# A recommendation kernel whose store is waited for on SyncE, with VectorE's rare-case test ahead of the last three groups

## The chip, the cores and the metric

The kernel runs on one core of a Trainium2 chip. The metric is the device time of one execution in microseconds (us), lower is better. A core has five engines: TensorE (PE; PEld is its weight load), VectorE (DVE), ScalarE (ACT), GpSimd (POOL) and SyncE (SP). Each has its own queue of instructions, taken in order, and they meet through semaphores. In profile rows a trailing q (POOLq, DVEq, SPq, PEldq) marks something that the engine's sequencer does alone, such as a branch, a wait or a DMA issue.

## The reference, cut to what matters

For 2048 rows with nine integer features and a price, three terms are added: a linear term, a factorization machine and a small dense network.

```python
feat[rows, off + idx] = 1.0                       # nine features of 19942, the last column price / 1000
logit_dense = feat @ w_dense + b_dense
logit_fm = 0.5 * sum(square(feat @ fm_v) - square(feat) @ square(fm_v), axis=1)
deep_in = concatenate([t[i] for t, i in zip(tables, ids)] + [price], axis=1)
h = relu(deep_in @ W1 + b1)                       # 256
h = relu(h @ W2 + b2)                             # 128
h = relu(h @ W3 + b3)                             # 64
return logit_dense + logit_fm + (h @ Wo + bo)[:, 0]
```

User and item numbers may be larger than their tables; the general rules for duplicate and out-of-range features have to hold for the seven small features too, though the data has all of these in range.

## The kernel before, in words

The 2048 rows are 16 tiles of 128. They are worked in nine groups: seven pairs of tiles (groups 0 to 6) and two single tiles (groups 7 and 8). LAST_PAIR is 6, GROUPS is 9, LONE is 2, EARLY_TILES is 14. The last three groups, called a, b and c in the code, are 6, 7 and 8, and their order on each engine is written out by hand.

SyncE (L311 to L317) issues four loads, waits for y_ready to reach 3, and issues the one store of the 2048 results from the tile y. It does not wait for that store. Its semaphore is out_done.

GpSimd (L320 to L353) makes a few constants and issues 32 indirect DMAs (L332), two for each tile, which fetch the user and item records. Then it loads the flag (L338), which says whether any small feature is out of range, and branches on it (L339). With the flag set, which this data never does, it would fetch rows for the general computation, wait for VectorE and for the first store, write the results a second time from the tile gy, and wait for that. In either case it ends with a wait for out_done (L353).

TensorE turns ids into one-hot rows and looks them up (L777 to L804), and runs the network: transposes (L815), first layer (L827), second (L837 and L839, into the PSUM bank psH2 for every group), third (L850) and fourth (L858). For the two single tiles the third layer is by token (L872), and VectorE does the product with Wo and the sum. The function layer2 (L830) waits for h2_ready, by which ScalarE says that it has read psH2 of the group before, and for h1a_ready and h1b_ready, the two halves of the first layer's activations (ScalarE's L381, VectorE's L607). ScalarE's own order at the end is L431 to L440: the second layer's activation of group b (L386) comes before the first layer's of group c (L381).

VectorE (L443 to L761) does half of the one-hot rows, the brand features (brand_block, L596 and L600), one half of the first layer's activations (h1b), and the factorization machine in the steps machine_sums (L622, L625), machine_squares (L632 to L635) and machine_fm (L640, L643). It loads the flag in the last turn of its loop (L679), runs the machine of group 5, and goes on to the last three groups (L682 to L692). Then it adds up the first 14 tiles (L695), and for each single tile the function lone multiplies (L701) and sums (L705), which raises y_ready. After all of that comes its own branch on the flag (L710), around the general computation of some sixty instructions, half of them in a loop over the 16 tiles, which ends in gy.

At the end of the block stands a barrier, in the trace under L128. Each of the other four engines drains and adds one to a semaphore. GpSimd drains, waits until all four have come (its first EVENT_SEMAPHORE), and lets all go (its second). The same barrier stands at the start of the program, under L1078.

Of the kernel before, what the change touches and what calls it, by code (L numbers as in the profile page):

```python
# [6 lines left out]
P = 128  # L7
BATCH = 2048
TILES = BATCH // P
# [49 lines left out]
LONE = 2  # L59
# [3 lines left out]
GROUPS = len(SIZES)  # L63
# [45 lines left out]
EARLY_TILES = TILES - LONE  # L109
# [12 lines left out]
def rec_kernel(nc, row_ids, slots, spread, ints, facts, user_rec, item_rec, tables, weights, out):  # L122
# [5 lines left out]
    with ExitStack() as ctx:  # L128
        def sb(name, shape, dt=fp32):
            return ctx.enter_context(nc.sbuf_tensor(name, shape, dt))  # L130
# [4 lines left out]
        def sem(name):  # L135
            return ctx.enter_context(nc.semaphore(name))
# [77 lines left out]
        lone_sums = sums[:, EARLY_TILES:].rearrange("p (t c) -> p t c", t=LONE)  # L214
        y = sb("y", [P, TILES])
        gfm = sb("gfm", [P, TILES])
        gdeep = sb("gdeep", [P, LONE])
        gy = sb("gy", [P, TILES])

        gkept = sb("gkept", [P, TILES, NFEAT])  # L220
        gidx = sb("gidx", [P, NFEAT], i32)
# [12 lines left out]
        psH3 = ps("psH3", [P, 512])  # L234
        psId = ps("psId", [P, 512])
        psY = psH3[:, P:P + TILES]
        psLone = (psId[:, 0:H3], psF[(GROUPS - 1) % 2][:, 0:H3])
        psFlag = psF[FLAG_GROUP % 2][0:1, 511:512]

        def ids_ps(t):  # L240
            return (psId, psH1[0], psH1[1], psH2, psH3, psX)[ID_BANKS[t]]

        def tiles(g):
            return slice(STARTS[g], STARTS[g] + SIZES[g])

        def tokens(g):
            return slice(STARTS[g] * P, (STARTS[g] + SIZES[g]) * P)
# [53 lines left out]
        gdve_done = sem("gdve_done")  # L301
        lone_done = sem("lone_done")
        y_ready = sem("y_ready")
        gy_ready = sem("gy_ready")
        out_done = sem("out_done")
        gout_done = sem("gout_done")

        block = ctx.enter_context(nc.Block())

        @block.sync  # L310
        def _(sp):  # L311
            sp.dma_start(rid_sb[:, :, :], row_ids).then_inc(rid_in, 16)
            sp.dma_start(slot_sb[:, :], slots).then_inc(slot_in, 16)
            sp.dma_start(emap[:, :, :, :], spread).then_inc(emap_in, 16)
            sp.dma_start(ids[:, :, :], ints).then_inc(ints_in, 16)
            sp.wait_ge(y_ready, LONE + 1)
            sp.dma_start(out.rearrange("(p t) -> p t", t=TILES), y[:, :]).then_inc(out_done, 16)  # L317

        @block.gpsimd
        def _(pool):  # L320
            nc.gpsimd.memset(ident[:, :], 0.0).then_inc(ident0, 1)
            nc.gpsimd.memset(ones[:, :], 1.0).then_inc(ones_ready, 1)
            pool.wait_ge(ident0, 1)
            nc.gpsimd.affine_select(out=ident[:, :], in_=ident[:, :], compare_op=ALU.not_equal, fill=1.0, base=0,
                                    pattern=[[-1, P]], channel_multiplier=1).then_inc(ident_ready, 1)

            for g in range(GROUPS):
                for t in range(STARTS[g], STARTS[g] + SIZES[g]):
                    for f, table, at in ((0, user_rec, 0), (1, item_rec, COL_ITEM)):
                        if t == 0 and f == 0:  # L330
                            pool.wait_ge(idx_ready, 1)
                        pool.indirect_dma_start(  # L332
                            out=Z[:, t, at:at + REC], out_offset=None, in_=table,
                            in_offset=bass.IndirectOffsetOnAxis(ap=ridx[:, f, t:t + 1], axis=0),
                        ).then_inc(rows_in[g], 16)

            pool.wait_ge(flag_ready, 1)
            outside_found = pool.value_load(flag[0:1, 0:1])  # L338
            with pool.If(outside_found > 0):  # L339
                with pool.Fori(0, TILES) as t:  # L340

                    pool.wait_ge(gidx_ready, t + 1)
                    pool.sem_inc(pool_turn, 1)
                    for f in range(NFEAT):
                        pool.indirect_dma_start(
                            out=grow[:, f, :], out_offset=None, in_=user_rec,
                            in_offset=bass.IndirectOffsetOnAxis(ap=gidx[:, f:f + 1], axis=0),
                        ).then_inc(grow_in, 16)
                pool.wait_ge(gy_ready, 2)
                pool.wait_ge(out_done, 16)  # L350
                pool.dma_start(out.rearrange("(p t) -> p t", t=TILES), gy[:, :]).then_inc(gout_done, 16)
                pool.wait_ge(gout_done, 16)
            pool.wait_ge(out_done, 16)  # L353

        @block.scalar
        def _(act):
# [26 lines left out]

            def h2_relu(g):
                act.wait_ge(h2_done, g + 1)
                nc.scalar.activation(h2[:, tokens(g)], psH2[:, 0:SIZES[g] * P], ACT.Relu,  # L386
                                     bias=par[:, PB2:PB2 + 1]).then_inc(h2_ready, 1)

            def h3_relu(g):
# [53 lines left out]
        def _(dve):  # L443
            done = [0]

            def mark(ins):

                ins.then_inc(dve_done, 1)
                done[0] += 1
                return done[0]  # L450
# [154 lines left out]
            def h1b(g):  # L605
                dve.wait_ge(h1_done, 2 * g + 2)
                nc.vector.tensor_scalar(h1[:, 1, tokens(g)], psH1[1][:, 0:SIZES[g] * P], par[:, PB1 + 1:PB1 + 2],  # L607
                                        0.0, ALU.add, ALU.max).then_inc(h1b_ready, 1)
# [4 lines left out]
            def machine_sums(groups):  # L613

                ts = tiles_of(groups)
                n = ts.stop - ts.start
                dve.wait_ge(brand_ready, 2 * (groups[-1] + 1))
                dve.wait_ge(small_ready, 2 * (groups[-1] + 1))
                for g in groups:
                    dve.wait_ge(rows_in[g], SIZES[g] * 2 * 16)  # L620
                pair = Z[:, ts, :].rearrange("p t (f c) -> p t f c", f=2)[:, :, :, 0:MACH]
                m = mark(nc.vector.tensor_tensor(terms[:, ts, TERM_ROWS:TERM_SUM, :], pair,  # L622
                                                 kept[:, ts, :].unsqueeze(3).to_broadcast([P, n, 2, MACH]), ALU.mult))
                dve.wait_ge(dve_done, m)
                return mark(nc.vector.reduce_sum(terms[:, ts, TERM_SUM, :],  # L625
                                                 terms[:, ts, 0:TERM_SUM, :].rearrange("p t s c -> p t c s"), AX))
# [42 lines left out]
            for g in range(1, LAST_PAIR):  # L669
# [10 lines left out]
                if g in MACHINE_AFTER:  # L680
                    m = machine(MACHINE_AFTER[g])
            a, b, c = LAST_PAIR, LAST_PAIR + 1, LAST_PAIR + 2  # L682
            m = machine_sums((a,))
            h1b(a)
            m = machine_squares((a,), m)
            m = machine_fm((a,), m)
            h1b(b)
            m = machine_sums((b, c))
            m = machine_squares((b, c), m)
            h1b(c)  # L690
            m = machine_fm((b, c), m)
            dve.wait_ge(dve_done, m)  # L692

            dve.wait_ge(deep_done, GROUPS - LONE)
            nc.vector.tensor_tensor(y[:, 0:EARLY_TILES], psY[:, 0:EARLY_TILES], sums[:, 0:EARLY_TILES], ALU.add)\  # L695
              .then_inc(y_ready, 1)

            def lone(i):

                dve.wait_ge(lone_done, i + 1)  # L700
                m = mark(nc.vector.scalar_tensor_tensor(out=lone_sums[:, i, 1:], in0=psLone[i],  # L701
                                                        scalar=0.0, in1=worow, op0=ALU.max, op1=ALU.mult))
                dve.wait_ge(dve_done, m)
                at = EARLY_TILES + i
                nc.vector.reduce_sum(y[:, at:at + 1], lone_sums[:, i, :], AX).then_inc(y_ready, 1)  # L705

            lone(0)
            lone(1)

            with dve.If(outside_found > 0):  # L710
                step = [0]

                def link(ins):
# [14 lines left out]
                with dve.Fori(0, TILES) as t:  # L728
                    at = [before]

                    def chain(ins):
# [20 lines left out]
                                                         in1=gsum[:, 0, E:E + 1], op0=ALU.mult, op1=ALU.add))  # L752
                    assert at[0] - before == steps

                before_last = step[0] + TILES * steps
                step[0] = before_last
                link(nc.vector.reduce_sum(gdeep[:, :], lone_sums[:, :, 1:], AX))
                nc.vector.tensor_tensor(gy[:, 0:EARLY_TILES], psY[:, 0:EARLY_TILES], gfm[:, 0:EARLY_TILES],
                                        ALU.add).then_inc(gy_ready, 1)
                nc.vector.tensor_tensor(gy[:, EARLY_TILES:], gdeep[:, :], gfm[:, EARLY_TILES:],  # L760
                                        ALU.add).then_inc(gy_ready, 1)  # L761

        @block.tensor
        def _(pe):
# [65 lines left out]
            def layer2(g):  # L830
                if g == 0:
                    hot_tiles(IDS_LAST[3])
                if g >= 1:
                    pe.wait_ge(h2_ready, g)
                n = SIZES[g] * P
                pe.wait_ge(h1a_ready, g + 1)
                nc.tensor.matmul(psH2[:, 0:n], w2s[:, 0, :], h1[:, 0, tokens(g)], start=True, stop=False)  # L837
                pe.wait_ge(h1b_ready, g + 1)
                nc.tensor.matmul(psH2[:, 0:n], w2s[:, 1, :], h1[:, 1, tokens(g)], start=False, stop=True)\  # L839
                    .then_inc(h2_done, 1)  # L840

            def layer3(g):
# [240 lines left out]
```

## Time and profile before

| | us |
|---|---|
| median of 3 runs | 57.9 |
| lowest and highest of them | 57.56 and 58.41 |
| the profiled execution's own time | 57.8 |
| its span, first to last instruction | 55.9 |

The span is what the trace shows; 1.9 us of the profiled execution's time lie around it. The mean granted TensorE clock was 0.953 of full speed. TensorE is busy in 83% of the span, VectorE in 62%, GpSimd in 57%, ScalarE in 43%. Sequencer work (branches, waits, drains, DMA issues) isn't counted as busy. All times below are from the span's start.

### The profile page before, as it was taken

The page shows a single profiled execution, that of the slowest core. Times are in us where ns is not written, and L with a number is a line of the kernel's source. Part 1 is how long each engine was busy: PE and PEld are TensorE (multiplying, and loading weights), DVE is VectorE, ACT ScalarE, POOL GpSimd, SP SyncE. Part 2 cuts the span into 40 slices and gives each one's busy share as a digit, 9 for nine tenths or more (in the row PEclk, how much of TensorE's full clock was granted, in tenths as well). Part 3 has the DMA queues.
Part 4 walks back from the last instruction along what each step waited for, and adds up shares of the span by engine and source line. Part 5 has one row for each costly group of instructions (what it writes and reads, how often), then busy time and mean ns, then how long its engine had stood idle before and what let it go on. Part 6 is the DMA issues. An engine that isn't in the chain of part 4 may idle for free.

```text
span 55.9 us, 1225 instructions
## 1 busy us (share of the span) xinstructions
PE 46.4 (83%) x429; PEld 33.9 (61%) x434; DVE 34.9 (62%) x125; ACT 23.8 (43%) x68; POOL 31.8 (57%) x39
## 2 busy tenths in 40 slices
PE   1999999899899999999999999999979979620000
PEld 0334346769676777978979789789548848510000
DVE  1119958999651999970898996864785848640000
ACT  0463235955667166355175165264355167300000
POOL 5067777667777777767777777767777300000000
PEclk9999999999999999999999999999999999996555
DMA  0499313222123312222222422133223200000000
GB/s 0 77 304 356 27 9 15 12 13 25 12 12 15 17 11 17 16 14 13 25 12 14 17 18 13 11 28 12 13 12 18 14 5 0 0 0 12 0 0 0
DMA packets 2182, 1.66 MB, mean 30 GB/s; under 512 B 1024, under 2 KB 1920, under 8 KB 2176
## 3 DMA queue, kind: packets, MB, share of 16 engines
q0 software_dynamic: 1024, 0.54, 18.2%
q1 hardware_dynamic: 720, 0.49, 3.4%
q10 hardware_dynamic: 432, 0.55, 2.9%
q8 instruction: 3, 0.05, 0.4%
q14 instruction: 3, 0.02, 0.1%
HBM read 1.58 MB, written 0.01 MB: 28 GB/s over the span
## 4 chain that ended last, share of the span: by engine, by line
PE 79%; ACT 4%; issue 3%; DVE 1%
PE psH L827 14%; PE psX L878 14%; PE psF L796 9%; PE psH L837 8%; PE psH L839 6%; PE psH L777 5%; PE psF L801 5%; PE psX L815 5%; PE psH L850 4%; PE psId L777 3%; PE psF L878 2%; ACT h L386 2%; PE psId L878 1%; PE psH L858 1%; PE psF L872 1%
## 5 line engine op out<-in xcount | busy, mean ns | idle before, releaser
L332 POOL DMA_INDIRECT Z<-user_rec,ridx x16 | 15.5, 970 | 6.4 <-issue 4.6
L332 POOL DMA_INDIRECT Z<-item_rec,ridx x16 | 15.5, 967 | 4.9 <-issue 4.9
L827 PE MATMUL psH<-XT,w_sb 101*128 101x256 f32 (+1 forms) x36 | 9.1, 375 | 0.2 <-ACT XT L377 0.2
L878 PE MATMUL psX<-still 128*128 128x512 bf16 x23 | 7.8, 511 | 1.4 <-DVE still L456 1.2
L386 ACT ACTIVATE h<-psH,facts_sb 128x256 f32<-128x256 f32 (+1 forms) x9 | 4.0, 449 | 9.1 <-PE psH L839 9.1
L827 PEld LDWEIGHTS psH<-XT,w_sb 101*128 101x128 f32 x36 | 5.9, 189 | 1.9 <-issue 1.4
L796 PE MATMUL psF<-part,hot 125*128 125x100 bf16 x96 | 7.0, 208 | 0.0
L607 DVE TENSOR_SCALAR h<-psH,facts_sb 128x256 f32<-128x256 f32 (+1 forms) x8 | 3.6, 449 | 5.1 <-PE psH L827 4.9
L878 PEld LDWEIGHTS psX<-still 128*128 128x128 bf16 x24 | 2.8, 124 | 5.5 <-issue 3.3
L796 PEld LDWEIGHTS psF<-part,hot 125*128 125x128 bf16 x96 | 5.6, 101 | 0.8
L837 PE MATMUL psH<-h,w_sb 128*128 128x256 f32 (+1 forms) x18 | 5.6, 390 | 0.2 <-ACT h L381 0.2
L381 ACT ACTIVATE h<-psH,facts_sb 128x256 f32<-128x256 f32 (+1 forms) x10 | 4.5, 451 | 2.3 <-PE psH L827 2.3
L801 PE MATMUL psF<-part,hot 124*128 124x53 bf16 x96 | 5.2, 188 | 0.0
L839 PE MATMUL psH<-h,w_sb 128*128 128x256 f32 (+1 forms) x18 | 4.9, 356 | 0.0
L625 DVE TENSOR_REDUCE terms<-terms 128x34 f32<-128x272 f32 (+1 forms) x6 | 4.6, 769 | 0.2
L583 DVE TENSOR_SCALAR hot<-psH,facts_sb 128x512 bf16<-128x512 f32 x5 | 3.6, 746 | 1.2 <-PE psH L777 1.2
L801 PEld LDWEIGHTS psF<-part,hot 124*128 124x128 bf16 x96 | 4.1, 97 | 0.0
L377 ACT COPY XT<-psX 101x256 f32<-101x256 f32 (+1 forms) x9 | 3.2, 357 | 2.0 <-PE psX L815 1.9
L815 PE MATMUL psX<-ident,Z 128*101 128x128 f32 x16 | 3.5, 289 | 0.4 <-ACT terms L372 0.2
L365 ACT ACTIVATE hot<-psH,facts_sb 128x512 bf16<-128x512 f32 x5 | 3.4, 689 | 0.6 <-PE psH L777 0.6
L583 DVE TENSOR_SCALAR hot<-psId,facts_sb 128x512 bf16<-128x512 f32 x3 | 2.2, 747 | 2.1 <-PE psId L777 2.1
L839 PEld LDWEIGHTS psH<-h,w_sb 128*128 128x128 f32 x18 | 3.3, 191 | 0.4
(100 smaller groups left out, 68.8 us busy)
## 6 DMA issues: line engine op xcount, KB each, us to landing
w_sb<-weights ACTq DMA_DIRECT2D x1, 352.0 KB, 4.4
emap<-spread SPq DMA_DIRECT2D x1, 256.0 KB, 4.1
Z<-user_rec,ridx POOLq DMA_INDIRECT x16, 3.1
Z<-item_rec,ridx POOLq DMA_INDIRECT x16, 2.9
tab<-tables ACTq DMA_DIRECT2D x1, 153.0 KB, 3.1
slot_sb<-slots SPq DMA_DIRECT2D x1, 128.5 KB, 2.9
ids<-ints SPq DMA_DIRECT2D x1, 72.0 KB, 4.1
facts_sb<-facts ACTq DMA_DIRECT2D x1, 35.0 KB, 2.1
```

The source lines that it names most:

```text
L332: pool.indirect_dma_start(out=Z[:, t, at:at + REC], out_offset=None, in_=table, in_offset=bass.IndirectOffsetOnAxis(ap=ridx[:, f, t:t + 1] ...
L381: nc.scalar.activation(h1[:, c, tokens(g)], psH1[c][:, 0:SIZES[g] * P], ACT.Relu, bias=par[:, PB1 + c:PB1 + c + 1]).then_inc((h1a_ready, h ...
L386: nc.scalar.activation(h2[:, tokens(g)], psH2[:, 0:SIZES[g] * P], ACT.Relu, bias=par[:, PB2:PB2 + 1]).then_inc(h2_ready, 1)
L583: nc.vector.tensor_scalar(hot[:, t].rearrange("p c n -> p (c n)"), ids_ps(t)[:, :], cst[:, C_NEAR:C_NEAR + 1], 0.0, ALU.add, ALU.max).then ...
L625: return mark(nc.vector.reduce_sum(terms[:, ts, TERM_SUM, :], terms[:, ts, 0:TERM_SUM, :].rearrange("p t s c -> p t c s"), AX))
L796: nc.tensor.matmul(brand_ps(g)[:, i, :], hot[0:BRAND_ROWS, t, 2 + c, :], part[k][0:BRAND_ROWS, o:o + BRAND_WIDE], start=(k == 0 and c == 0 ...
L801: last = nc.tensor.matmul(small_ps(g)[:, i, :], hot[0:n, t, c, :], part[k][0:n, c * SMALL_COLS:(c + 1) * SMALL_COLS], start=(k == 0 and c ...
L815: last = nc.tensor.transpose(psX[0:DEEP, t * P:(t + 1) * P], Z[:, STARTS[g] + t, COL_DEEP:COL_ITEM_MACH], ident[:, :])
L827: nc.tensor.matmul(psH1[c][:, 0:SIZES[g] * P], w1s[:, c * P:(c + 1) * P], XT[:, tokens(g)], start=True, stop=True).then_inc(h1_done, 1)
L837: nc.tensor.matmul(psH2[:, 0:n], w2s[:, 0, :], h1[:, 0, tokens(g)], start=True, stop=False)
L839: nc.tensor.matmul(psH2[:, 0:n], w2s[:, 1, :], h1[:, 1, tokens(g)], start=False, stop=True)\
L878: nc.tensor.matmul(bank[:, :], still[:, 0:P], still[:, :], start=True, stop=True)
```

## The change

SyncE waits for out_done after it has issued the store; GpSimd has no wait for it any more, and with the flag set it writes nothing itself (the tile gy, the second store and their semaphores go). VectorE's branch moves from behind all of its work to ahead of the last three groups, right behind the machine of group 5, and has one way for each outcome. With no feature out of range it does what it did: the machine of the last three groups, the three h1b, the early sums, the two lone sums. With one out of range it computes the general terms, puts them where the sums are read, and does h1b, the early sums and the lone sums there. The wait that stood at L692, ahead of the early sums, is gone. The second layer of group 8 writes a bank of its own, psF[1], and waits for its last readers (brand_ready and small_ready of group 7) and no longer for h2_ready.

```diff
+        psH2Last = psF[(GROUPS - LONE) % 2]
...
+        def h2_ps(g):
+            return psH2Last if g == GROUPS - 1 else psH2
...
             sp.dma_start(out.rearrange("(p t) -> p t", t=TILES), y[:, :]).then_inc(out_done, 16)
+            sp.wait_ge(out_done, 16)
...
-                pool.wait_ge(gy_ready, 2)
-                pool.wait_ge(out_done, 16)
-                pool.dma_start(out.rearrange("(p t) -> p t", t=TILES), gy[:, :]).then_inc(gout_done, 16)
-                pool.wait_ge(gout_done, 16)
-            pool.wait_ge(out_done, 16)
...
-                nc.scalar.activation(h2[:, tokens(g)], psH2[:, 0:SIZES[g] * P], ACT.Relu,
+                nc.scalar.activation(h2[:, tokens(g)], h2_ps(g)[:, 0:SIZES[g] * P], ACT.Relu,
...
+            def early_sums():
+                dve.wait_ge(deep_done, GROUPS - LONE)
+                nc.vector.tensor_tensor(y[:, 0:EARLY_TILES], psY[:, 0:EARLY_TILES], sums[:, 0:EARLY_TILES], ALU.add)\
+                  .then_inc(y_ready, 1)
+
+            def lone_products(i):
                 dve.wait_ge(lone_done, i + 1)
+                return nc.vector.scalar_tensor_tensor(out=lone_sums[:, i, 1:], in0=psLone[i], scalar=0.0, in1=worow,
+                                                      op0=ALU.max, op1=ALU.mult)
+
+            def lone_sum(i):
                 at = EARLY_TILES + i
                 nc.vector.reduce_sum(y[:, at:at + 1], lone_sums[:, i, :], AX).then_inc(y_ready, 1)
...
-            with dve.If(outside_found > 0):
+            with dve.If(outside_found < 1):
+                m = machine_sums((a,))
+                h1b(a)
+                m = machine_squares((a,), m)
+                m = machine_fm((a,), m)
+                h1b(b)
+                m = machine_sums((b, c))
+                m = machine_squares((b, c), m)
+                h1b(c)
+                m = machine_fm((b, c), m)
+                early_sums()
+                for i in range(LONE):
+                    m = mark(lone_products(i))
+                    dve.wait_ge(dve_done, m)
+                    lone_sum(i)
+
+            with dve.Else():
                 step = [0]
...
+                step[0] = before + TILES * steps
+                link(nc.vector.tensor_copy(sums[:, 0:EARLY_TILES], gfm[:, 0:EARLY_TILES]))
+                link(nc.vector.tensor_copy(lone_sums[:, :, 0], gfm[:, EARLY_TILES:]))
+                for g in range(LAST_PAIR, GROUPS):
+                    h1b(g)
+                early_sums()
+                for i in range(LONE):
+                    link(lone_products(i))
+                    lone_sum(i)
...
-                if g >= 1:
+                if g == GROUPS - 1:
+                    pe.wait_ge(brand_ready, 2 * (GROUPS - LONE + 1))
+                    pe.wait_ge(small_ready, 2 * (GROUPS - LONE + 1))
+                elif g >= 1:
                     pe.wait_ge(h2_ready, g)
...
-                nc.tensor.matmul(psH2[:, 0:n], w2s[:, 0, :], h1[:, 0, tokens(g)], start=True, stop=False)
+                nc.tensor.matmul(h2_ps(g)[:, 0:n], w2s[:, 0, :], h1[:, 0, tokens(g)], start=True, stop=False)
```

## Rows read from the trace of the kernel before

**Rows 1.** The page's head and the busy time of each engine.

```profile
span 55.9 us, 1225 instructions
...
PE 46.4 (83%) x429; PEld 33.9 (61%) x434; DVE 34.9 (62%) x125; ACT 23.8 (43%) x68; POOL 31.8 (57%) x39
```

**Rows 2.** The chain that ended last: start us, us, what.

```profile
49.38 0.23 DVE sums L701
...
49.64 0.22 DVE y L705
```

**Rows 3.** Timeline after 49: start us, us, engine, line, operation.

```profile
49.88 0.35 SPq L317 DMA_DIRECT2D out<-y  x1
```

**Rows 4.** DMA issues: the last number is us from issue to landing.

```profile
w_sb<-weights ACTq DMA_DIRECT2D x1, 352.0 KB, 4.4
...
out<-y SPq DMA_DIRECT2D x1, 8.0 KB, 2.6
```

**Rows 5.** Line L128, the end of the program: duration in ns, start us.

```profile
L128 POOLq EVENT_SEMAPHORE  x2: 17/17/17, 55.4 to 55.8; - x2
...
L128 PEldq DRAIN  x1: 485/485/485, 48.9 to 48.9; - x1
L128 DVEq DRAIN  x1: 45/45/45, 50.3 to 50.3; - x1
L128 SPq DRAIN  x1: 123/123/123, 50.3 to 50.3; - x1
L128 POOLq COMPARE_BRANCH  x1: 38/38/38, 52.5 to 52.5; - x1
L128 POOLq DRAIN  x1: 2678/2678/2678, 52.6 to 52.6; - x1
...
L128 PEldq EVENT_SEMAPHORE  x1: 51/51/51, 55.9 to 55.9; - x1
```

**Rows 6.** Timeline of POOL after 42.

```profile
42.83 0.94 POOL L332 DMA_INDIRECT Z<-item_rec,ridx  x1 [0.30 <-issue]
```

**Rows 7.** The same barrier at the start of the program, POOL's part.

```profile
L1078 POOLq EVENT_SEMAPHORE  x2: 17/17/17, 0.5 to 0.6; - x2
...
L1078 POOLq DRAIN  x1: 187/187/187, 0.3 to 0.3; - x1
```

**Rows 8.** Branches on VectorE (L710) and POOL (L339); VectorE's load of the flag.

```profile
L710 DVEq COMPARE_BRANCH  x1: 72/72/72, 49.7 to 49.7; - x1
...
L679 DVEq TENSOR_LOAD <-flag x1: 546/546/546, 39.1 to 39.1; - x1
...
L339 POOLq COMPARE_BRANCH  x1: 50/50/50, 29.3 to 29.3; - x1
```

**Rows 9.** Timeline of VectorE from 41.5.

```profile
41.56 0.20 DVE L643 SCALAR_TENSOR_TENSOR sums<-sq,terms 128x2 f32<-128x2 f32 x1
41.69 0.22 DVE L622 TENSOR_TENSOR terms<-Z,kept 128x68 f32<-128x68 f32 x1
...
43.18 0.48 DVE L607 TENSOR_SCALAR h<-psH,facts_sb 128x256 f32<-128x256 f32 x1 [0.63 <-PE psH L827]
...
45.26 0.35 DVE L607 TENSOR_SCALAR h<-psH,facts_sb 128x128 f32<-128x128 f32 x1 [0.69 <-PE psH L827]
...
48.13 0.17 DVE L695 TENSOR_TENSOR y<-psH,sums 128x14 f32<-128x14 f32 x1
48.66 0.23 DVE L701 SCALAR_TENSOR_TENSOR sums<-psId,w_sb 128x64 f32<-128x64 f32 x1 [0.35 <-PE psId L872]
```

**Rows 10.** Timeline of ScalarE and TensorE around the ninth group's second layer.

```profile
46.83 0.37 ACT L386 ACTIVATE h<-psH,facts_sb 128x128 f32<-128x128 f32 x1 [0.22 <-PE psH L839]
...
47.26 0.37 ACT L381 ACTIVATE h<-psH,facts_sb 128x128 f32<-128x128 f32 x1
...
47.77 0.46 PE L837 MATMUL psH<-h,w_sb 128*128 128x128 f32 x2 [0.21 <-ACT h L381]
```

**Rows 11.** Line L836, TensorE's separate wait ahead of a second layer.

```profile
L836 PEldq EVENT_SEMAPHORE  x9: 51/51/51, 18.0 to 47.7; - x9
```

More of the change, by code:

```diff
@@ L216, in rec_kernel @@
         gfm = sb("gfm", [P, TILES])
-        gdeep = sb("gdeep", [P, LONE])
-        gy = sb("gy", [P, TILES])
         gkept = sb("gkept", [P, TILES, NFEAT])
@@ L303, in rec_kernel @@
         y_ready = sem("y_ready")
-        gy_ready = sem("gy_ready")
         out_done = sem("out_done")
-        gout_done = sem("gout_done")
         block = ctx.enter_context(nc.Block())
@@ L682, in _ @@
             a, b, c = LAST_PAIR, LAST_PAIR + 1, LAST_PAIR + 2
[L683 to L698, printed above, removed]
+            def early_sums():
[3 more added lines that the diff above has]
+            def lone_products(i):
                 dve.wait_ge(lone_done, i + 1)
-                m = mark(nc.vector.scalar_tensor_tensor(out=lone_sums[:, i, 1:], in0=psLone[i],
-                                                        scalar=0.0, in1=worow, op0=ALU.max, op1=ALU.mult))
-                dve.wait_ge(dve_done, m)
+                return nc.vector.scalar_tensor_tensor(out=lone_sums[:, i, 1:], in0=psLone[i], scalar=0.0, in1=worow,
+                                                      op0=ALU.max, op1=ALU.mult)
+            def lone_sum(i):
                 at = EARLY_TILES + i
                 nc.vector.reduce_sum(y[:, at:at + 1], lone_sums[:, i, :], AX).then_inc(y_ready, 1)
-            lone(0)
-            lone(1)
-            with dve.If(outside_found > 0):
+            with dve.If(outside_found < 1):
[14 more added lines that the diff above has]
+            with dve.Else():
                 step = [0]
@@ L753, in _ @@
                     assert at[0] - before == steps
[L755 to L761, printed above, removed]
+                step[0] = before + TILES * steps
[7 more added lines that the diff above has]
+                    lone_sum(i)
         @block.tensor
@@ L836, in layer2 @@
                 pe.wait_ge(h1a_ready, g + 1)
-                nc.tensor.matmul(psH2[:, 0:n], w2s[:, 0, :], h1[:, 0, tokens(g)], start=True, stop=False)
+                nc.tensor.matmul(h2_ps(g)[:, 0:n], w2s[:, 0, :], h1[:, 0, tokens(g)], start=True, stop=False)
                 pe.wait_ge(h1b_ready, g + 1)
-                nc.tensor.matmul(psH2[:, 0:n], w2s[:, 1, :], h1[:, 1, tokens(g)], start=False, stop=True)\
+                nc.tensor.matmul(h2_ps(g)[:, 0:n], w2s[:, 1, :], h1[:, 1, tokens(g)], start=False, stop=True)\
                     .then_inc(h2_done, 1)
```

## The prediction

> **What bounds the kernel now.** I read four views, in this order. The page's head gives the span, 55.9 us, and TensorE as the busiest engine [rows 1]; but a busy share is an average, and the change touches the end, so the share decides nothing here. The chain of waits shows what the end hangs on: TensorE, ScalarE and VectorE hand the last tiles to each other, down to VectorE's last product at 49.38 and last sum at 49.64 to 49.86 [rows 2]. The store is issued at 49.88 [rows 3] and lands 2.6 us later [rows 4], so at 52.5. The chain stops there, and the span goes on for 3.4 us. What fills them stands only in the rows of line L128 [rows 5], because drains and waits are not busy time. There the reader is to see this order: TensorE drains from 48.9 to 49.4, VectorE and SyncE are through by 50.4. GpSimd, which alone waits for the store, takes its branch at 52.5 and starts a DRAIN at 52.6 that lasts 2.68 us, to 55.3. Then come its two semaphore instructions at 55.4 and 55.8, and the last engine leaves at 55.9. GpSimd's own last work was an indirect DMA at 42.83 to 43.77 [rows 6], and its sequencer had passed its branch on the flag at 29.3 [rows 8]. So nothing but the wait for the store keeps that DRAIN from running nine microseconds earlier. Three limits stand one after the other: the last tiles to 49.9, the store to 52.5, GpSimd's DRAIN and the barrier to 55.9.
>
> **Part 1, who waits for the store.** Removed: GpSimd's wait, ahead of its branch and DRAIN. Added: SyncE's wait, ahead of its DRAIN. Nothing is queued behind SyncE's wait but that DRAIN and the barrier. On GpSimd nothing of the data's path follows. GpSimd's DRAIN can start when its last indirect DMA is issued, 43.8. At the 2.68 us of its row it ends at 46.5; if it also waits until those records have landed, somewhat later, with 6 us to spare before 52.5. The work that hides it is the rest of the last tiles and the store. Uncovered it would cost its 2.68 us again.
>
> What is late next is SyncE: the store lands at 52.5 as before, SyncE's DRAIN takes 0.12 [rows 5], with a hop of 0.03 its sign reaches GpSimd at about 52.65. GpSimd's first semaphore instruction comes at 52.7. Its second came 0.4 us after the first at the end (55.4 to 55.8) [rows 5], and 0.1 us after it in the same barrier at the start (0.5 to 0.6) [rows 7]. I take the 0.4, from the same place in the program, and keep the 0.1 as the other end. So the second stands at 53.1, and the last engine leaves 0.1 later: span 53.2. Against 55.9 that is -2.7; with the short gap it is 52.9, -3.0. The other end is that the DRAIN is paid after the landing all the same (a rival below): 0.
>
> The DRAIN at the start took 0.19 us [rows 7], the one at the end 2.68. The profile does not say what the long one waits for. If it is the 32 indirect DMAs, or anything that GpSimd does once behind its last work, it is hidden.
>
> **Part 2, VectorE's branch.** Removed from the end: a branch at 49.7 of 0.07 us [rows 8]; VectorE's DRAIN began at 50.3 [rows 5], so a taken branch and all up to the DRAIN cost 0.6 us, and nobody waited. In its place comes the jump over the other way, at the same spot. SyncE's sign at 52.65 covers it by more than 2 us; beyond that it would cost one for one.
> Added: a branch behind L643 at 41.56, ahead of L622 at 41.69 [rows 9]. The flag's load is not moved; it began at 39.1 and took 0.55 [rows 8], so its value is there. The bounds: 0.07 where the code runs on straight, 0.6 where it is as dear as the taken one. Straight on is nearer, as the common way is the one that follows directly. Queued behind it are L622 and L625, then h1b(a), for which TensorE's second layer of group 6 waits. But VectorE stands idle for 0.63 us ahead of that h1b and again for 0.69 ahead of the next [rows 9]: both bounds fit into the first. What it costs now: 0; without the cover 0.07 to 0.6. Nothing is gained by it either, since h1b starts when TensorE is ready.
> The Trainium skill speaks against this part (Runtime: NRT & Kernel Launch, section Instruction fetch mechanics): instructions are fetched ahead only in sequence, and a taken branch out of the fetched window stalls for a fetch from memory. No row here shows such a stall. By that rule the time would be the one of the third and fourth cases below.
>
> **Part 3, the wait at L692.** It held the early sums back behind L643. They ran at 48.13, and after them VectorE idled 0.35 us for TensorE's product of the first single tile, until 48.66 [rows 9]. Up to 0.1 us of gain in front of that idle time is worth 0; nor can it lose, as an instruction goes away.
>
> **Part 4, a bank for group 8's second layer.** The wait for h2_ready is for ScalarE's activation at 46.83 to 47.20; but ScalarE then does group 8's own first layer, 47.26 to 47.63, which the same matmul has to wait for, and TensorE starts at 47.77 [rows 10]. The wait removed is always over before the one that stays. The new ones, for features of group 7, ended before the loop did. So the bank gives 0. TensorE has one separate wait instruction of 51 ns ahead of each second layer [rows 11]. With three conditions in place of two there may be one more of those on the path, or one fewer: -0.05 to +0.05, and I take 0, as in group 8 that instruction is there in either case.
>
> **The sum.** Profiled execution: span 55.9 - 2.7 + 0 + 0 + 0 = 53.2, and with the 1.9 us around the span 55.1. The median of the runs is 0.1 above the profiled execution, so I forecast 55.2. Own range of this case: 54.7 (short gap, 0.05 on the path, and 0.1 to 0.2 of the scatter of the runs) to 55.8 (0.3 us of the branch exposed, and scatter).
>
> **Rivals.**
> 1. GpSimd pays anyway: the change doesn't do what it says. The 2.68 us belong to whatever the engine does first after a long rest, or its part of the barrier cannot be done ahead. For it: GpSimd rested from 43.8 to 52.5, and the DRAIN at the start, with no rest before it, was short. Against it: its branch at 52.5 took 38 ns right after the landing, so its sequencer woke at once; it is the DRAIN that is long, and the DRAIN comes early now. Time: 55.9 + 0.1 + 1.9 = 57.9, no change.
> 2. One stall for code at VectorE's new branch. The nearest rows for what it costs are transfers from memory: the 8 KB store took 2.6 us, the longest load 4.4 [rows 4]. At 2.6, less the idle 0.63 [rows 9], 2.0 us come to the surface: 55.2 + 2.0 = 57.2, which is within 2% of before. With 4.4 it would be 59.0. For it: code follows for both ways, and VectorE has never branched so far ahead of its end. Against it: the taken branch at 49.7, over some sixty instructions, had all behind it within 0.6 us.
> 3. The other side, slower: the same stall twice, at the branch and again further down the common way, because fetching ahead has lost its thread. 2 x 2.6 - 0.63 - 0.69 = 3.9 us come to the surface: 59.1. It decides from the point where VectorE's stalls exceed idle time by the 2.7 us that part 1 brings; one stall of 3.4 or more would do it too. For and against it stands the same as in case 2, with the 0.6 us counting twice.
>
> **How the numbers follow.** Forecast 0.83 (55.2); GpSimd pays anyway 0.08 (57.9); one stall 0.05 (57.2); slower by stalls 0.04 (59.1). About 2% is what a measurement of this kernel tells from no change. Faster by more than that is the forecast alone, 0.83; within 2% are the first two rivals, 0.13; slower 0.04. The range starts at the forecast's low end, 54.7, and reaches up to 56.6, where a branch of 0.6 us without its cover (55.8) and half of GpSimd's DRAIN left behind the landing (55.2 + 1.3 = 56.5) still lie inside; the rivals beyond it hold 0.17.
>
> **What would show it.** Right: GpSimd's DRAIN under the last line starts about 43.8 and ends before 50; SyncE's DRAIN is the last of the five, at 52.5 to 52.7; GpSimd's two semaphore instructions stand at about 52.7 and 53.1; the store is issued at 49.9 still, 0.1 either way. VectorE's branch stands near 41.6 with L622 within 0.2 of it, and L607 of group 6 still begins where TensorE lets it, near 43.2, after idle time. The second layer of group 8 starts about 0.14 behind ScalarE's L381 as before. Wrong: a GpSimd DRAIN of over 2 us behind 52.5, a gap of over a microsecond on VectorE behind the new branch, a store issued later than 50.3, or a VectorE DRAIN later than SyncE's.

## The result, and the profile after

The changed kernel took 54.89 us (median of 4 runs, 54.19 to 56.14) where the kernel before took 57.73 beside it: the ratio is 0.948, with a 95% interval from 0.935 to 0.961. The forecast was 55.2, range 54.7 to 56.6. On a second chip, in a longer comparison, the ratio was 0.952 (0.948 to 0.956), 54.48 against 57.37 us. Ratios and intervals, here and below, compare the runs in the faster of the two states that executions of a kernel fall into; the medians beside them are of all runs.

The profiled execution took 56.14 us with a span of 54.0, more than the median, and that has to be cleared away first. The windows of TensorE show it; the columns are the stretch, its length, the busy time of PE, PEld, DVE, ACT and POOL, then PEclk, the share of the DMA engines and GB/s.

```profile
42.00:43.50 1.50, 1.42 (x8) 1.34 (x8) 0.91 (x3) 0.78 (x2) 1.20 (x2) 1.00 0.31 18
44.00:45.00 1.00, 1.00 (x4) 0.82 (x4) 0.54 (x4) 0.27 (x1) 0.00 (x0) 0.50 0.37 15
45.00:46.00 1.00, 1.00 (x4) 0.82 (x4) 0.00 (x0) 0.15 (x1) 0.00 (x0) 0.50 0.05 6
47.00:49.00 2.00, 1.79 (x16) 1.41 (x12) 1.70 (x8) 1.27 (x4) 0.00 (x0) 0.99 0.00 0
```

From 44 to 46 the granted clock is 0.50, the 1.2 GHz level, in a stretch in which the kernel before had 1.00. TensorE had been busy 1.42 of the 1.50 us ahead of it (1.46 in the kernel before), so no idle time of TensorE that the change had made stands in front of the fall. The store was therefore issued at 51.10, 1.2 us later than before [rows 3]. In the profile of the same kernel on the second chip the clock did not fall, and there the store was issued at 49.67. I read the end of the program in both. First the rows of line L128 in the first profile, which answer to [rows 5]:

```profile
L128 POOLq EVENT_SEMAPHORE  x2: 17/17/17, 53.8 to 53.9; - x2
L128 POOLq DRAIN  x1: 17923/17923/17923, 29.4 to 29.4; - x1
...
L128 PEldq DRAIN  x1: 483/483/483, 50.1 to 50.1; - x1
L128 DVEq DRAIN  x1: 41/41/41, 51.5 to 51.5; - x1
L128 SPq COMPARE_BRANCH  x1: 33/33/33, 53.6 to 53.6; - x1
L128 SPq DRAIN  x1: 7/7/7, 53.8 to 53.8; - x1
...
L128 PEldq EVENT_SEMAPHORE  x1: 51/51/51, 53.9 to 53.9; - x1
```

GpSimd's DRAIN now starts at 29.4, behind the branch at which its sequencer arrives early, and runs for 17.9 us, to 47.3, beside its own last indirect DMAs. The store, issued at 51.10, lands at 53.6. SyncE takes 0.2 us for the end of its block, GpSimd's two semaphore instructions are at 53.8 and 53.9, and the last engine leaves at 54.0. So 0.4 us stand behind the landing, where there had been 3.4. The second profile (span 52.4, second chip) says the same, 1.6 us earlier; line L128, the store's issue, and its landing:

```profile
L128 POOLq EVENT_SEMAPHORE  x2: 17/17/17, 52.2 to 52.3; - x2
L128 POOLq DRAIN  x1: 17775/17775/17775, 29.1 to 29.1; - x1
...
L128 SPq COMPARE_BRANCH  x1: 33/33/33, 52.0 to 52.0; - x1
...
L128 PEldq EVENT_SEMAPHORE  x1: 51/51/51, 52.3 to 52.3; - x1
```

```profile
49.67 0.35 SPq L317 DMA_DIRECT2D out<-y  x1
```

```profile
out<-y SPq DMA_DIRECT2D x1, 8.0 KB, 2.3
```

VectorE's new branch, in the timeline of the second profile, which answers to [rows 9]:

```profile
41.26 0.16 DVE L639 SCALAR_TENSOR_TENSOR sums<-sq,terms 128x2 f32<-128x2 f32 x1
41.47 0.23 DVE L618 TENSOR_TENSOR terms<-Z,kept 128x68 f32<-128x68 f32 x1
...
42.97 0.48 DVE L603 TENSOR_SCALAR h<-psH,facts_sb 128x256 f32<-128x256 f32 x1 [0.62 <-PE psH L829]
...
45.05 0.35 DVE L603 TENSOR_SCALAR h<-psH,facts_sb 128x128 f32<-128x128 f32 x1 [0.69 <-PE psH L829]
```

From L639 to L618 it is now 0.21 us instead of 0.13: the branch costs 0.08 on VectorE's queue. The idle time ahead of the first-layer activation shrinks from 0.63 to 0.62, and the second one is 0.69 as before. Both activations still start as TensorE lets them, so none of it reaches the path.

### The profile page after: what moved, and what is told of

It reads as the page before. It is cut to its first block, busy times and chain, and to the rows that moved or that the text cites. A ratio compares the mean times of both kernels' runs of the same rounds, so it can differ in the third digit from the quotient of the medians.

```text
span 54.0 us, 1225 instructions
## 1 busy us (share of the span) xinstructions
PE 47.9 (89%) x429; PEld 34.8 (64%) x434; DVE 34.9 (65%) x125; ACT 23.8 (44%) x68; POOL 31.9 (59%) x39
## 4 chain that ended last, share of the span: by engine, by line
PE 86%; ACT 4%; issue 2%; DVE 1%
PE psH L829 16%; PE psX L883 14%; PE psF L798 9%; PE psH L842 8%; PE psH L844 7%; PE psX L817 5%; PE psH L779 5%; PE psF L803 5%; PE psH L855 5%; PE psId L779 3%; PE psF L883 2%; ACT h L382 2%; PE psId L883 2%; PE psH L863 1%; PE psF L842 1%
## 5 line engine op out<-in xcount | busy, mean ns | idle before, releaser
L829 PE MATMUL psH<-XT,w_sb 101*128 101x256 f32 (+1 forms) x36 | 9.6, 391 | 0.3 <-ACT XT L373 0.2
L829 PEld LDWEIGHTS psH<-XT,w_sb 101*128 101x128 f32 x36 | 6.4, 205 | 2.1 <-issue 1.6
L817 PEld LDWEIGHTS psX<-ident,Z 128*101 128x101 f32 x16 | 2.5, 170 | 1.7 <-issue 1.0
```

The source lines that it names most:

```text
L817: last = nc.tensor.transpose(psX[0:DEEP, t * P:(t + 1) * P], Z[:, STARTS[g] + t, COL_DEEP:COL_ITEM_MACH], ident[:, :])
L829: nc.tensor.matmul(psH1[c][:, 0:SIZES[g] * P], w1s[:, c * P:(c + 1) * P], XT[:, tokens(g)], start=True, stop=True).then_inc(h1_done, 1)
```

## The experiments

The theory: all of the gain is GpSimd's DRAIN, moved in front of the store's landing; VectorE's branch and the bank give nothing. Its rivals: the other parts have a share; the 2.68 us belong to any DRAIN after a rest, and went for another reason.

### Each part alone

**Part 1 alone** (label p1_sync_waits_alone):

```diff
             sp.dma_start(out.rearrange("(p t) -> p t", t=TILES), y[:, :]).then_inc(out_done, 16)
+            sp.wait_ge(out_done, 16)
...
                 pool.wait_ge(gout_done, 16)
-            pool.wait_ge(out_done, 16)
```

> The kernel before with part 1 alone: SyncE waits for the store, GpSimd doesn't. Theory (GpSimd's DRAIN was all of the gain): 2.8 us faster, the same as the whole change within 0.2; GpSimd's DRAIN ends before 50, the last engine leaves 0.4 us after the store has landed. Rival (VectorE's branch or the bank brought a part of it): under 2.4 us faster.

Measured: 54.63 us against 57.37, ratio 0.953 (0.949 to 0.956). The whole change beside it had 0.952. In its profile GpSimd's DRAIN ended at 46.9, the store landed at 52.0, and the last engine left at 52.4. Two lines carry the gain.

**Part 2 alone**, with the bank as before and GpSimd waiting (label p2_branch_ahead_alone). It is the changed kernel with this taken back:

```diff
-        psH2Last = psF[(GROUPS - LONE) % 2]
+        psH2Last = psH2
...
             sp.dma_start(out.rearrange("(p t) -> p t", t=TILES), y[:, :]).then_inc(out_done, 16)
-            sp.wait_ge(out_done, 16)
...
+            pool.wait_ge(out_done, 16)
...
-                if g == GROUPS - 1:
-                    pe.wait_ge(brand_ready, 2 * (GROUPS - LONE + 1))
-                    pe.wait_ge(small_ready, 2 * (GROUPS - LONE + 1))
-                elif g >= 1:
+                if g >= 1:
                     pe.wait_ge(h2_ready, g)
```

> VectorE's branch ahead of the last three groups and its two ways, with GpSimd waiting for the store as before and the second layer in its old bank. Theory: 0 within 0.3 us; the branch costs about 0.1 us on VectorE's queue, in idle time. Rival (the branch reaches the path, or the end without the old branch gains): over 0.3 us slower or faster.

Measured: ratio 0.995 (0.990 to 0.9998), which would be some 0.3 us faster, at the edge of what I had allowed; but the median of all its twelve runs, 57.52 us, is not below the 57.37 of the kernel before, so no gain is shown. Line L128 has a difference that isn't VectorE's:

```profile
L128 POOLq EVENT_SEMAPHORE  x2: 17/17/17, 54.6 to 54.7; - x2
...
L128 DVEq DRAIN  x1: 41/41/41, 49.8 to 49.8; - x1
...
L128 POOLq COMPARE_BRANCH  x1: 38/38/38, 51.7 to 51.7; - x1
L128 POOLq DRAIN  x1: 2678/2678/2678, 51.9 to 51.9; - x1
```

GpSimd's DRAIN is 2.68 us long as in [rows 5], but its two semaphore instructions stand at 54.6 and 54.7, 0.1 apart and not 0.4. GpSimd's own code differs here too: the second store, which never runs, is gone from it. Whether that is what takes the pause away was not tried. The tail from the store's landing to the end is 3.0 us here (51.7 to 54.7), against 3.4.

**The bank alone** (label p4_bank_alone):

```diff
+        psH2Last = psF[(GROUPS - LONE) % 2]
...
-                if g >= 1:
+                if g == GROUPS - 1:
+                    pe.wait_ge(brand_ready, 2 * (GROUPS - LONE + 1))
+                    pe.wait_ge(small_ready, 2 * (GROUPS - LONE + 1))
+                elif g >= 1:
                     pe.wait_ge(h2_ready, g)
...
```

> The kernel before with the bank of group 8's second layer alone. Theory: 0 within 0.1 us in the trace, since ScalarE's first layer of group 8 comes after the reading that the removed wait was for. Rival (the old bank held TensorE back): TensorE's matmul starts less than 0.1 us after ScalarE's first-layer activation has ended, against 0.14 before, and the store is issued 0.1 to 0.3 us earlier.

Measured: ratio 0.999 (0.996 to 1.001). The timeline, which answers to [rows 10]:

```profile
46.69 0.37 ACT L390 ACTIVATE h<-psH,facts_sb 128x128 f32<-128x128 f32 x1 [0.22 <-PE psH L846]
...
47.12 0.37 ACT L385 ACTIVATE h<-psH,facts_sb 128x128 f32<-128x128 f32 x1
...
47.63 0.46 PE L844 MATMUL psF<-h,w_sb 128*128 128x128 f32 x2 [0.21 <-ACT h L385]
```

ScalarE's first layer ends at 47.49 (47.12 + 0.37) and TensorE starts at 47.63, 0.14 later as before. The bank does nothing, as it had been argued from the order of ScalarE's instructions.

**The whole change beside its parts** (label whole_change_beside_its_parts), the kernel unchanged:

> The whole change, beside its parts on one chip. Theory: as part 1 alone within 0.2 us, 2.8 us faster than before. Rival (the parts help each other): 0.5 us or more faster than part 1 alone. The granted clock fell to half for 3.4 us in the first profile of the change; if that belongs to the change it is there again, if it is chance it is gone or elsewhere, and then the store is issued at 49.9.

Measured: 54.48 us. The difference from part 1 alone, 0.15 us, is inside the intervals. The clock did not fall in this profile, and the store was issued at 49.67: the stretch at half clock in the first one belongs to that execution.

### What the 2.68 us are

**One more DRAIN, early** (label d1_early_drain_too), in the kernel before:

```diff
+            pool.drain()
             pool.wait_ge(flag_ready, 1)
```

> The kernel before with one more DRAIN on GpSimd, behind its 32 indirect DMAs and ahead of the flag; the wait for the store stays on GpSimd. It tells what the 2.68 us are. Theory A (GpSimd owes it once behind its indirect DMAs): the early DRAIN is long, the last one behind the store takes about 0.2 us, and the kernel is 2.4 to 3.0 us faster, with no wait moved. Rival B (every DRAIN after a long rest takes it): the last DRAIN still takes 2.7 us, no change.

Measured: 54.67 us against 57.07 on this third chip, ratio 0.953 (0.946 to 0.961), 2.7 us faster by the ratio. Here are the early DRAIN, and line L128 with the wait for the store still on GpSimd:

```profile
L337 POOLq DRAIN  x1: 18277/18277/18277, 28.6 to 28.6; - x1
```

```profile
L128 POOLq EVENT_SEMAPHORE  x2: 17/17/17, 52.8 to 52.9; - x2
...
L128 POOLq COMPARE_BRANCH  x1: 37/37/37, 52.2 to 52.2; - x1
L128 POOLq DRAIN  x1: 41/41/41, 52.3 to 52.3; - x1
```

The last DRAIN is down from 2678 ns to 41. So the time is owed once, by the first DRAIN behind GpSimd's work, and an added instruction, which pays it early, gives nearly the whole gain without moving any wait. That the indirect DMAs are what owes it is argued and not shown: no run left them out, and the DRAIN at the start, with no work ahead of it [rows 7], does not tell them from other work. The pause of 0.4 us on GpSimd is there too, now between its DRAIN (52.3) and its first semaphore instruction (52.8).

**Other work ahead of the wait** (label d2_work_ahead_of_the_wait), in the kernel before:

```diff
+            pool.wait_ge(y_ready, LONE + 1)
+            nc.gpsimd.memset(ident[:, :], 0.0)
             pool.wait_ge(out_done, 16)
```

> The kernel before with a memset of 0.2 us on GpSimd once all sums are there, ahead of its wait for the store. Theory A (owed behind the indirect DMAs): the memset doesn't pay it, the last DRAIN takes 2.7 us, no change. Rival B (the first thing that the engine does after a rest is dear): the memset takes it, the last DRAIN is short, and the kernel is 2 us or more faster.

Measured: ratio 1.000 (0.996 to 1.004). The memset ran in 0.20 us at 49.9, 2.5 us ahead of the DRAIN, and the DRAIN still took 2678 ns at 52.4. An ordinary instruction does not pay it. Nor is the rest its cause: in the run above GpSimd rested for 5 us between its two DRAINs, and the second was short. The rival of the rest has fallen.

**The DRAIN started with the store** (label d3_drain_starts_with_the_store), in the changed kernel:

```diff
                         ).then_inc(grow_in, 16)
+            pool.wait_ge(y_ready, LONE + 1)
```

> The whole change, with GpSimd waiting until all sums are there, as the store is issued, and then draining. It measures the cover. Theory: the DRAIN starts at 49.9 and takes 2.7 us, so it ends at 52.6, as the store lands; 0 to 0.4 us slower than the whole change. If the DRAIN needs more than its 2.68 us in company of the store, the difference shows it; if it needs nothing here, there is none.

Measured: ratio 0.958 (0.951 to 0.964), against 0.952 and 0.946 for the whole change on the two other chips, so 0.3 to 0.7 us slower by the ratios; the whole change did not run on this chip, and the trace is the better measure. Line L128:

```profile
L128 POOLq EVENT_SEMAPHORE  x2: 17/17/17, 52.6 to 52.7; - x2
...
L128 POOLq COMPARE_BRANCH  x1: 38/38/38, 49.7 to 49.7; - x1
L128 POOLq DRAIN  x1: 2678/2678/2678, 49.8 to 49.8; - x1
...
L128 SPq DRAIN  x1: 7/7/7, 52.4 to 52.4; - x1
```

The DRAIN starts at 49.8, takes its 2678 ns, and ends at 52.5, just behind SyncE's at 52.4; GpSimd's first semaphore instruction comes at 52.6, 0.2 later than SyncE alone would allow. This is the edge of the cover: a DRAIN that starts as the store is issued is all but hidden.

### A surprise at VectorE's branch

**The two ways swapped** (label b1_common_way_behind_a_jump), in the changed kernel:

```diff
-            with dve.If(outside_found < 1):
+            with dve.If(outside_found > 0):
...
-                m = machine_sums((a,))
+                step = [0]
...
             with dve.Else():
...
-                step = [0]
+                m = machine_sums((a,))
```

> The whole change with VectorE's two ways swapped: the general one stands first, and the common one is reached by a taken branch over it. It measures the taken branch in the place where I had allowed 0.6 us. Theory: L622's successor starts 0.5 to 0.7 us later than with the straight branch, the idle 0.6 us ahead of the next first-layer activation takes it, and the time is that of the whole change within 0.2 us. Rival (code has to be fetched from memory): VectorE stands for 2 us or more, and the kernel is 1.5 us or more slower than the whole change.

Measured: 53.42 us against 57.07, ratio 0.933 (0.926 to 0.940). Both theories had missed that: by the ratios it is 0.7 to 1.1 us faster than the whole change (0.952 and 0.946 on two other chips), and side by side, below, 1.0. The timeline of VectorE shows the taken branch:

```profile
41.93 0.16 DVE L639 SCALAR_TENSOR_TENSOR sums<-sq,terms 128x2 f32<-128x2 f32 x1
42.28 0.23 DVE L618 TENSOR_TENSOR terms<-Z,kept 128x68 f32<-128x68 f32 x1 [0.19 <-issue]
...
43.27 0.48 DVE L603 TENSOR_SCALAR h<-psH,facts_sb 128x256 f32<-128x256 f32 x1
```

From L639 to L618 it is 0.35 us, so the taken branch over the general way costs 0.22 on the queue against 0.08 for the straight one. That is far from the 0.6 I had allowed, and it can't make anything faster. The gain stands in another row, the time from the store's issue to its landing:

```profile
out<-y SPq DMA_DIRECT2D x1, 8.0 KB, 1.4
```

1.4 us, where the same 8 KB took 2.6 in the kernel before [rows 4] and 2.3 above. The windows over the store tell what was beside it, first in the whole change, then with the ways swapped:

```profile
43.50:44.50 1.00, 1.00 (x6) 0.90 (x7) 0.76 (x5) 0.27 (x1) 0.05 (x1) 1.00 0.33 17
50.00:50.80 0.80, 0.00 (x0) 0.00 (x0) 0.00 (x0) 0.00 (x0) 0.00 (x0) 1.00 0.14 20
```

```profile
43.50:44.50 1.00, 1.00 (x7) 0.86 (x7) 0.90 (x5) 0.27 (x1) 0.09 (x1) 1.00 0.35 25
50.40:51.40 1.00, 0.00 (x0) 0.00 (x0) 0.00 (x0) 0.00 (x0) 0.00 (x0) 1.00 0.09 8
```

20 GB/s over 0.8 us are 16 KB, and the store has 8. With the ways swapped it is 8 GB/s over 1.0 us, the 8 KB of the store alone, and between 43.5 and 44.5 there are 8 KB more than in the whole change (25 against 17 GB/s). The trace has one packet of 8 KB of the instruction queue there and none beside the store; in the whole change it is the reverse. And of the sixteen parts in which the store's landing is signalled, fifteen come within 0.2 us of each other in the kernels with that packet, and the last one 0.8 to 1.2 us behind them; with the ways swapped all sixteen come within 0.2 us. The store's 144 packets show a part of why: nine of them, one sixteenth, start only as the fetch's packet ends (in the kernel before the fetch runs from 51.13 to 51.44, these nine from 51.43 to 51.50, and the 135 others are through by 50.94). The trace doesn't name a packet's DMA engine; that the fetch and these nine share one is read from their times. The wait behind the fetch is 0.3 to 0.6 us in the profiles with it. The rest of the delay lies between the last of the nine packets and its signal, 0.8 to 1.0 us where the others take 0.4, and why is open. The new theory: VectorE's jump over code at the very end sets off a fetch of the next piece of code, and one DMA engine has the fetch and its share of the store at once. The kernel before jumps at its end too, over the general way [rows 8].

The Trainium skill bears on this twice. Runtime: NRT & Kernel Launch, section Instruction fetch mechanics, says that a taken branch out of the fetched window stalls for its target. In no run here did VectorE stand for as long as a transfer takes (the taken branch cost it 0.22 us); whether the jump's target lay outside the fetched window, no run shows. What the trace shows is a fetch behind the jump whose price another transfer pays. And DMA: Bandwidth & Descriptors, section Queues, rings and completion order, says that a DMA engine takes turns between its queues by whole packets, with which the nine packets behind the fetch's one agree.

**No jump, because the general way is gone** (label c1_no_general_way_on_VectorE), part 1 alone with the block behind this line left out of VectorE, so that rows with small features out of range would not be computed:

```diff
-            with dve.If(outside_found > 0):
...
```

> Part 1 alone, and VectorE's general way with its branch left out (rows with small features out of range would not be computed; this data has none). The store took 2.3 to 2.6 us to land in every kernel in which VectorE jumps over code at the end, and 1.4 in the one where it does not. Theory (VectorE's jump at the end sets off a fetch of code that holds up a share of the store): no fetch beside the store, it lands in 1.4, and the kernel is 0.8 to 1.1 us faster than part 1 alone. Rival (the shorter landing came from the place of the branch or from chance): 2.3 or more, and the time of part 1 alone.

Measured: 53.69 us against 57.43, ratio 0.936 (0.933 to 0.940). Part 1 alone had 0.953 on another chip, which makes it 0.017 x 57.4 = 0.95 us faster. It was not run on this one. The whole change was, with 0.946, and against that it is 0.6 us faster in time, and 0.95 in the span (medians 51.35 and 52.3). So the 0.8 to 1.1 us are there within the span, and in time the gain is between 0.6 and 0.95. The store:

```profile
out<-y SPq DMA_DIRECT2D x1, 8.0 KB, 1.4
```

**The same code, the jump held back** (label c2_jump_held_until_the_store_has_landed), in part 1 alone:

```diff
+            dve.wait_ge(out_done, 16)
             with dve.If(outside_found > 0):
```

> Part 1 alone, and VectorE waits for the store ahead of its branch at the end. All instructions stay, only the jump comes later. Theory (the jump's fetch holds up the store): the store lands in 1.4 us, VectorE jumps behind it and drains 0.6 us later, as the last of the engines; the end comes 0.9 earlier for the store and 0.5 to 0.6 later for the jump, so 0.3 to 0.4 us faster than part 1 alone. Rival (the store is slow for another reason): it lands in 2.3 or more, and the kernel is 0.5 us slower than part 1 alone.

Measured: 54.21 us, ratio 0.947 (0.943 to 0.951). Against part 1 alone, which had 0.953 on another chip, that would be 0.3 us faster, but the whole change's own ratio differs as much between these two chips (0.952 and 0.946), and on this one it is level with this kernel (54.27 us). So no gain in time is shown. The span is 0.4 us shorter than that of either, 51.9 against 52.3. Line L128 and the store:

```profile
L128 POOLq EVENT_SEMAPHORE  x2: 17/17/17, 51.8 to 51.8; - x2
...
L128 SPq DRAIN  x1: 7/7/7, 51.2 to 51.2; - x1
L128 DVEq DRAIN  x1: 44/44/44, 51.7 to 51.7; - x1
...
L128 PEldq EVENT_SEMAPHORE  x1: 51/51/51, 51.9 to 51.9; - x1
```

```profile
out<-y SPq DMA_DIRECT2D x1, 8.0 KB, 1.5
```

The store lands in 1.5, and VectorE, which now jumps behind it, drains last, at 51.7, 0.5 behind SyncE. The 8 KB packet of the instruction queue moves with the jump: the jump is at 51.07, the packet at 52.27, 1.2 us behind it as before and too late to meet the store. In the code nothing but the moment of the jump differs from part 1 alone, so the jump is what makes the store land late.

**Swapped ways again, beside the whole change** (labels b2_common_way_behind_a_jump_again and w2_whole_change_again):

> The whole change with VectorE's two ways swapped, again, on the chip of the two runs above and below. Theory: the store lands in 1.4 us, no code is fetched beside it, and the kernel is 0.9 to 1.2 us faster than the whole change. Rival (chance of one chip): the time of the whole change.

> The whole change, as the measure for the three runs beside it. Theory and rival: 2.7 to 2.9 us faster than before, the store lands in 2.3 to 2.6 us.

Measured: 53.26 us, ratio 0.929 (0.925 to 0.932), and 54.27 us, ratio 0.946 (0.941 to 0.950). The store landed in 1.4 and in 2.4. The whole change came out 3.1 us faster than before by its ratio, somewhat more than the 2.9 expected. The swapped ways are 1.0 us faster than the change on the same chip, and so the best of the kernels run here.

## Why the prediction was right

The time came out 2.84 us down (57.73 to 54.89) where the forecast had 2.7, and for the reason given: GpSimd's DRAIN no longer stands behind the store. That the two numbers are so close is in part luck, as two terms of the sum were off in opposite directions.

- **Part 1, who waits for the store: right, its tail sized 0.3 too large.** The DRAIN moved ahead of the landing and its 2.68 us went; part 1 alone has the gain of the whole. It ended at 47.3 and not at 46.5, with 5 us or more of cover in each profile of the changed kernel. That is 3.5 us behind the end of the last indirect DMA's instruction (at 43.87 in that profile; 3.3 in the others that let it go early), and not 2.68. Behind the landing I had put 0.7 us (52.5 to 53.2), 0.4 of it for the distance between GpSimd's semaphore instructions at the end of the kernel before [rows 5]. It was 0.1 as at the start of the program [rows 7], the end of the range that I had kept and not chosen; SyncE's end of block took 0.2 in place of 0.15 (of which the hop of 0.03 stood in no row). Measured: 0.4 us from landing to end, so the end moved up by 3.0 and not by 2.7.
- **The 1.9 us around the span: taken as fixed, and it was not.** On the second chip the span fell by 3.1 us (medians 55.5 and 52.4), and the time by 2.8 to 2.9, because what lies around the span grew from 1.9 to 2.2 us; on the first chip it was 2.0 to 2.2 in the changed kernel. This 0.3 hides the 0.3 of the tail. Why it grows, no trace shows, as it lies outside them.
- **Part 2, VectorE's branch: right.** 0.08 us on the queue, at the low bound, all of it in idle time. That nobody waits for the jump at the end was wrong, in both kernels. I had looked for who waits for VectorE, and found that SyncE's sign comes later; the one who pays is the store, 0.9 to 1.0 us of it. As the jump is in both kernels, the difference between them isn't touched.
- **Part 3, the wait at L692: not tried by itself.** The early sums ended ahead of an idle stretch, which grew from 0.35 us to 0.48 in the profiles of the changed kernel, and part 2 alone, which contains it, shows no gain that VectorE made.
- **Part 4, the bank: right,** 0.999 with an interval around 1, and the same 0.14 us between ScalarE and TensorE.
- **Rival 1, GpSimd pays anyway:** fallen. A DRAIN placed right behind the indirect DMAs is paid there, and the next one takes 41 ns; a rest brings none back.
- **Rivals 2 and 3, stalls for code at the branch:** fallen as stalls. The straight branch costs 0.08 us and the taken one 0.22. Code is fetched because of a jump, but it held up a transfer and not the engine.
- **The steps named in advance:** the DRAIN did end before 50 and SyncE's was the last. One sign of being wrong came up: the store was issued at 51.10 in the first profile, past the 50.3. It was the granted clock, which nothing in the prediction had; without its fall the issue was at 49.67. The DRAIN was written down as starting at 43.8; its record starts at 29.4, as the sequencer reaches it while earlier work is still queued, and only its end says when the engine was done.

## What to carry to other kernels

Read what the barrier at the end waits for: drains and waits aren't in the busy time or the chain, and here 2.68 us of 55.9 stood in one row of them. Where GpSimd has issued indirect DMAs, it should be let go to its DRAIN, or be given one, before the last transfer lands, and an engine with nothing left to finish should do the last waiting. Then look at the last store's time to landing beside what the sequencers do at that moment: a branch over rarely used code is better placed some microseconds ahead of it, with the way that is taken standing last.

## What the runs showed of the hardware that was not expected

- GpSimd's DRAIN behind 32 indirect DMAs took 2678 ns in each of five kernels that held it back behind a wait, even 8 us after the last of them; a second DRAIN took 41 ns, and a memset ahead of the first did not shorten it. Let go to it early, it ended 3.3 to 3.5 us behind the last of them. What it does in that time no row tells, nor whether other work of GpSimd would bring it about.
- A taken branch of VectorE over sixty to seventy instructions is followed by an 8 KB fetch of code 1.1 to 2 us later. Beside a store of 8 KB it delays one sixteenth of it: 2.3 to 2.6 us to landing with it (ten profiles), 1.4 to 1.5 without (four).
- GpSimd's sequencer pauses for 0.4 us at its end in the kernel before, with the bank alone, and in the first two DRAIN experiments, ahead of one or the other of its semaphore instructions, and not in the others. Its cause stays open.
- The time around the span goes with the kernel: 1.9 us in the kernel before, with the bank alone and in the first two DRAIN experiments, 2.0 to 2.2 in the changed kernel and what was made from it, and 2.3 in part 1 alone and the two experiments made from it. Its cause stays open, and it is as large as the smaller differences here.
- The granted clock fell to 0.50 for some 3.4 us in one profiled execution of the changed kernel, at some 1.2 us of cost (the store issued at 51.10 against 49.88), and in none of the other profiles before VectorE's last sum.
